# A four-layer graph network on one core: the attention's rows of -e_i go through a DRAM scratch, and the orders are laid out anew

**Profiler page.** One profiled execution on the slowest core, in us unless ns is written; L12 is line 12 of the kernel. 1 busy time (PEld: TensorE's weight loads), 2 busy tenths in 40 slices (PEclk: granted clock), 3 DMA queues, 4 the chain that ended last, 5 costly groups with the idle time before them and its releaser, 6 DMA issues. The chain is left out here.

```text
span 882.7 us, 22629 instructions
## 1 busy us (share of the span) xinstructions
PE 809.8 (92%) x8265; PEld 721.6 (82%) x8296; DVE 765.8 (87%) x1852; ACT 476.6 (54%) x1012; POOL 382.3 (43%) x333
## 2 busy tenths in 40 slices
PE   0579899999999999999999999999999999999834
PEld 0569789999898989899898989899898989988624
DVE  3747589999989899999999899998999899898966
ACT  0444556566565756566565756566565746545431
POOL 3223243635535454635535454634535454625232
PEclk9889999999999999999999999999999999999967
DMA  6110101002020201102020201102020200000000
GB/s 169 60 60 3 60 1 61 2 2 73 1 73 2 74 1 21 54 1 74 1 74 1 74 1 23 52 2 74 1 74 1 73 2 14 2 1 14 1 13 25
DMA packets 29112, 29.02 MB, mean 33 GB/s; under 512 B 2302, under 2 KB 20682, under 8 KB 28874
## 3 DMA queue, kind: packets, MB, share of 16 engines
q1 hardware_dynamic: 29002, 27.58, 10.1%
HBM read 23.38 MB, written 4.19 MB: 31 GB/s over the span
## 5 line engine op out<-in xcount | busy, mean ns | idle before, releaser
L1773 DVE SCALAR_TENSOR_TENSOR S<-nei,hx,adj_on 128x512 bf16<-128x512 f32 x256 | 185.2, 787 | 8.2 <-ACT nei L762 7.4
L1052 PEld LDWEIGHTS psum<-g,aT 128*128 128x128 f32 x1024 | 121.2, 195 | 13.8 <-issue 13.3
L1052 PE MATMUL psum<-g,aT 128*128 128x128 f32 x1024 | 121.7, 278 | 1.7 <-DVE g L1575 1.5
L1299 PEld LDWEIGHTS psum<-gp,S 128*128 128x128 bf16 x3072 | 100.7, 98 | 16.5 <-issue 11.4
L485 POOL TENSOR_TENSOR ln_rs<-ln_ve,half_pow 128x4 f32<-128x4 f32 x64 | 71.8, 1122 | 96.3 <-DVE ln_ve L1517 93.7
L1299 PE MATMUL psum<-gp,S 128*128 128x66 bf16 x3072 | 105.8, 195 | 7.6 <-DVE S L1773 5.1
L548 POOL TENSOR_TENSOR gp<-gf,gp 128x1056 bf16<-128x1056 f32 x16 | 35.3, 2206 | 135.1 <-ACT gp L783 135.1
L954 PE MATMUL psum<-c_hi,w_hi 128*128 128x258 f32 (+1 forms) x272 | 81.6, 300 | 0.0
L956 PE MATMUL psum<-c_hi,w_lo 128*128 128x258 f32 (+1 forms) x272 | 76.7, 282 | 0.0
L955 PE MATMUL psum<-c_lo,w_hi 128*128 128x258 f32 (+1 forms) x272 | 76.4, 281 | 0.0
L568 POOL TENSOR_TENSOR fm<-ue,fm 128x512 f32<-128x512 f32 x16 | 24.4, 1526 | 105.0 <-DVE ue L1816 104.9
(11 more groups left out here) (235 smaller groups left out, 2298.3 us busy)
## 6 DMA issues: line engine op xcount, KB each, us to landing
a_nat<-in_adj_dram SPq DMA_DIRECT2D x16, 1024.0 KB, 6.1
x_in<-in_x_dram SPq DMA_DIRECT2D x16, 256.0 KB, 6.2
out_dram<-fm SPq DMA_DIRECT2D x16, 256.0 KB, 2.3
ker_kadj<-in_L_gnn_conv_w_dram SPq DMA_DIRECT2D x1, 1088.0 KB
rz<-in_L_gnn_w_ih_dram SPq DMA_DIRECT2D x1, 384.0 KB
gf<-in_L_gnn_w_hh_dram SPq DMA_DIRECT2D x1, 192.0 KB
q<-in_L_gnn_W_dram SPq DMA_DIRECT2D x2, 64.0 KB, 5.5
aB<-in_L_gnn_a_dram SPq DMA_DIRECT2D x1, 128.0 KB
```

The costliest lines, as they stand in the source:

```text
L1052: ins = pe.matmul(bank(at)[:, t * P:(t + 1) * P], aT[b][:, j, t * P:(t + 1) * P], g[:, j, :], start=(j == 0), stop=(j == T - 1), skip_grou ...
L1299: ins = pe.matmul(dst, S[i % 2][:, j, tn * P:(tn + 1) * P], gp[p][:, j, i, :, :].rearrange("p s c -> p (s c)"), start=(j == 0 and p == 0), ...
L1773: ins = dve.scalar_tensor_tensor(out=S[i % 2][:, j, :], in0=nei[:, i, :], scalar=hx[:, j, D + i:D + i + 1], in1=adj_on[b][:, j, :], op0=AL ...
```

**Timings so far.**

| | before |
|---|---|
| median of 3 runs | 886.21 us (885.92 to 888.04) |
| profiled execution, its own time | 884.51 us |
| its span in the trace | 882.7 us |
| PE (TensorE matmul) busy | 809.8 us, 92% |
| DVE (VectorE) busy | 765.8 us, 87% |
| ACT (ScalarE) busy | 476.6 us, 54% |
| POOL (GpSimd) busy | 382.3 us, 43% |
| DMA | 29.02 MB, mean 33 GB/s |
| granted TensorE clock, mean | 0.976 of full speed |

**Computes.**

```python
def _L3_gnn_ref(x, adj, W, a):                      # x [16, 512, 128], adj [16, 512, 512]
    h = einsum('bni,io->bno', x, W)                 # -> [b, head, n, 32]
    e_i = einsum('bhnd,hd->bhn', h, a[:, :32])
    e_j = einsum('bhmd,hd->bhm', h, a[:, 32:])
    e = e_i[:, :, :, None] + e_j[:, :, None, :]
    e = where(e > 0, e, 0.2 * e)
    e = where(adj[:, None] > 0, e, -9e15)
    return einsum('bhnm,bhmd->bhnd', softmax(e, -1), h)   # heads side by side

x = x + L0(relu(layernorm(x)))                      # normalised adjacency, 128x128 weight
x = x + L1(relu(layernorm(x)))                      # the same kind, with alpha * identity
x = x + L2(relu(layernorm(x)))                      # convolutions, exp(-distance) messages, GRU
x = x + L3(relu(layernorm(x)))
```

**Change tried.** The row products, their PSUM banks, their four ScalarE copies and the VectorE step `split_ei` go, and so do their set-up constants. `do_ei` becomes four transposes of the 8 columns of `hx` (e_j and e_i of 4 heads) that the product with `wx` has already made, ScalarE takes 8 rows of the result with its sign turned, and the sync engine stores four of the rows (8 KB) to a DRAM tensor and loads each head's row of 2 KB back to all 128 partitions. The PSUM banks of most steps and the order of the steps on TensorE, ScalarE, VectorE and GpSimd are written anew, with the waits that follow from the banks; the arithmetic of the other steps is as it was.

```diff
+    row_dram = nc.dram_tensor("row_dram", [GRAPHS, HEADS, N], F32, kind="Internal").ap()
...
-        eh = sb("eh", [P, N], F32R)
+        eh = sb("eh", [2 * HEADS, N])
...
+            def rows_out(q):
+                sp.wait_ge(eh_ok, q + 1)
+                sp.dma_start(row_dram[q], eh[HEADS:2 * HEADS, :]).then_inc(rows_stored, 16)
+
+            def rows_in(q, i):
+                sp.wait_ge(rows_stored, 16 * (q + 1))
+                if past(q):
+                    sp.wait_ge(S_ok, 4 * (q - 1) + i + 1)
+                else:
+                    sp.wait_ge(set_dve, SET_DVE)
+                sp.dma_start(nei[:, i, :], row_dram[q, i].partition_broadcast(P)).then_inc(nei_ok[i], 16)
+
             def turn(g):
                 if there(g - 3):
                     store(g - 3)
                 if there(g + 2) and past(g + 2):
                     next_graph(g + 2)
+                if there(g - 1):
+                    rows_out(g - 1)
+                    rows_in(g - 1, 0)
+                    rows_in(g - 1, 1)
+                    rows_in(g - 1, 2)
+                    rows_in(g - 1, 3)
...
             def take_ei(q):
                 act.wait_ge(ei_lin, q + 1)
-                act.wait_ge(ei_rows, 4 * q)
+                act.wait_ge(rows_stored, 16 * q)
                 act.wait_ge(mx_ok, q)
-                act.activation(eh[:, :], bank(EI_BANK), ACT.Copy).then_inc(eh_hi_ok, 1)
-
-            def take_rows(q, i):
-                act.wait_ge(ei_rows, 4 * q + i + 1)
-                act.wait_ge(S_ok, 4 * q)
-                act.activation(nei[:, i, :], bank(ROW_BANK[i]), ACT.Copy).then_inc(nei_ok, 1)
+                act.activation(eh[:, :], bank(EI_BANK)[0:2 * HEADS, :], ACT.Identity, scale=-1.0).then_inc(eh_ok, 1)
...
             def do_ei(q):
-                pe.wait_ge(hT_ok[3], q + 1)
-                pe.wait_ge(bf_ok, 2 * q)
-                pe.matmul(bank(EI_BANK), w_ei[:, :], hT[3][:, :], start=True, stop=True, skip_group_check=True
-                          ).then_inc(ei_lin, 1)
+                pe.wait_ge(hx_ok, 2 * (q + 1))
+                for t in range(T):
+                    ins = pe.transpose(bank(EI_BANK)[0:2 * HEADS, t * P:(t + 1) * P], hx[:, t, D:WX], ident[:, :])
+                ins.then_inc(ei_lin, 1)
...
-            def do_rows(q, i):
-                if i == 0:
-                    pe.wait_ge(eh_ok, q + 1)
...
-                pe.matmul(bank(ROW_BANK[i]), sel[:, i, :], eh[:, :], start=True, stop=True, skip_group_check=True
-                              ).then_inc(ei_rows, 1)
...
-            def split_ei(q):
-                dve.wait_ge(eh_hi_ok, q + 1)
-                dve.tensor_tensor(eh[32:64, :], bank(EI_BANK)[32:64, :], eh[32:64, :].bitcast(F32), ALU.subtract
-                                  ).then_inc(eh_ok, 1)
...
             def masks(q, i):
-                dve.wait_ge(nei_ok, 4 * q + i + 1)
+                dve.wait_ge(nei_ok[i], 16 * (q + 1))
```

The orders are long lists of steps. Three moves in TensorE's turn stand for them: the first two transposes of the adjacency now close the turn before, for the graph after next; `do_ei` comes behind both parts of `do_hx` and ahead of the long convolution run of pieces 0 to 6; the fourth distance product comes behind the convolution. Cut to these:

```diff
-                if there(g + 1):
-                    turn_a(g + 1, 0)
-                    turn_a(g + 1, 1)
...
-                    do_ei(g - 1)
-                    do_hx(g - 1, 1)
...
                 if there(g - 1):
+                    do_hx(g - 1, 0)
+                    do_hx(g - 1, 1)
...
+                    do_ei(g - 1)
+                if there(g):
+                    do_conv2(g, range(0, 6))
...
+                if there(g):
+                    do_dist(g, 3)
+                    do_gru_h(g, 2)
                 if there(g + 1):
                     linear(1, g + 1)
-                if there(g):
-                    do_gru_h(g, 1)
+                if there(g + 2):
+                    turn_a(g + 2, 0)
+                    turn_a(g + 2, 1)
```

More of the change, by code:

```diff
@@ L50, in build_gnn @@
         psum = ctx.enter_context(nc.psum_tensor("psum", [P, 8, N], F32))
[L51 to L64, removed]
+        A_BANK = (4, 0, 1, 1)
+        H_BANK = (6, 1, 7, 5)
+        LIN_BANK = (5, 1, 7)
+        AGG_BANK = (1, 4)
+        S_BANK, CONV1_BANK = 6, 2
+        ODD_BANK, EVEN_BANK = 5, 6
+        DIST_BANK = (2, 0, 2, 3)
+        NMP_BANK = 3
+        GRU_BANK = (1, 7, 2, 5)
+        HX_BANK = (5, 7)
+        EI_BANK, GUARD_BANK, MEAN_BANK = 7, 4, 6
+        ALL_BANK = (7, 4)
+        HEAD_BANK = (4, 3, 1, 0)
         def bank(i):
@@ L298, in build_gnn @@
         ei_lin = sem("ei_lin")
-        eh_hi_ok = sem("eh_hi_ok")
         eh_ok = sem("eh_ok")
-        ei_rows = sem("ei_rows")
-        nei_ok = sem("nei_ok")
+        rows_stored = sem("rows_stored")
+        nei_ok = [sem(f"nei_ok{i}") for i in range(HEADS)]
         mx_ok = sem("mx_ok")
@@ L595, in turn @@
                     residual2(g - 1)
-                if there(g - 3):
-                    finish(g - 3)
+                if there(g):
+                    norm(2, g)
+                if first(g + 1):
+                    norm_powers()
                 if there(g + 1):
@@ L608, in turn @@
                 if there(g + 1):
+                    scale_y0(g + 1)
+                if there(g):
+                    kernel_adj(g, 1)
+                if there(g - 2):
+                    fallback(g - 2)
+                if there(g + 1):
                     norm(1, g + 1)
                 if there(g):
[L611 to L615, removed]
+                    kernel_adj(g, 2)
+                if there(g - 1):
+                    weigh_f(g - 1)
                 if there(g):
-                    kernel_adj(g, 2)
                     kernel_adj(g, 3)
                 if there(g - 1):
-                    weigh_f(g - 1)
+                    mean_col(g - 1)
             run(turn)
@@ L809, in turn @@
             def turn(g):
+                if first(g):
+                    weights_hi(1)
+                if there(g + 1):
+                    take_aT(g + 1, 0)
+                    take_aT(g + 1, 1)
                 if there(g - 1):
@@ L828, in turn @@
                     gates(g - 1, 3)
+                if first(g):
+                    weights_hi(2)
+                if there(g - 1):
                     new_gate(g - 1)
-                if there(g - 2):
-                    take_mean(g - 2)
                 if there(g + 1):
[L833 to L841, removed]
+                    take_aT(g + 1, 2)
                 if there(g - 2):
@@ L860, in turn @@
                     take_aT(g + 1, 3)
+                if there(g):
+                    take_h2_hi(g)
+                    take_hT(2, g)
+                if there(g - 2):
+                    take_head(g - 2, 1)
+                    take_head(g - 2, 2)
+                    take_all(g - 2, 1)
                 if first(g):
@@ L884, in turn @@
                 if there(g):
+                    sums_hi(g)
                     exps(g, 0)
-                    relu_msg(g)
+                if there(g - 1):
+                    take_hx(g - 1, 0)
+                    take_hx(g - 1, 1)
+                if there(g):
                     exps(g, 1)
@@ L889, in turn @@
                     take_ei(g - 1)
-                    take_hx(g - 1, 0)
-                    take_hx(g - 1, 1)
+                if first(g + 1):
+                    weights_hi(0)
+                if there(g):
+                    exps(g, 2)
+                if there(g - 1):
+                    exp_e(g - 1)
                 if there(g + 1):
@@ L961, in turn_a @@
                 if j == 0:
[L962 to L963 removed]
+                    if there(q - 3):
+                        pe.wait_ge(z_ok, q - 2)
+                    elif there(q - 2):
+                        pe.wait_ge(y1_ok, q - 1)
                     elif past(q):
[L965 removed]
+                        pe.wait_ge(aT_ok, 4 * q - 3)
                     if first(q - 1):
[L967 removed]
+                        pe.wait_ge(set_dve, 9)
+                    if first(q - 2):
+                        pe.wait_ge(set_dve, 11)
                 if j == 1:
                     if there(q - 2):
[L970 removed]
+                        pe.wait_ge(ker_ok, 4 * q - 6)
                     elif past(q):
[L972 removed]
+                        pe.wait_ge(aT_ok, 4 * q - 2)
                 if j == 2:
                     if there(q - 2):
[L975 removed]
+                        pe.wait_ge(q2_ok, 4 * q - 7)
                     elif past(q):
[L977 to L979 removed]
+                        pe.wait_ge(g1_ok, q)
                 if j == 3:
[L981 removed]
+                    pe.wait_ge(aT_ok, 4 * q + 3)
                 for t in range(T):
@@ L989, in turn_h @@
                 if i == 0:
-                    pe.wait_ge(aT_ok, 4 * q + 1)
-                if i == 1:
[L992 to L999, removed]
+                    if there(q - 3):
+                        pe.wait_ge(meanh_ok, q - 2)
+                    elif there(q - 2):
+                        pe.wait_ge(u_part, 2 * (q - 1))
+                    elif past(q):
+                        pe.wait_ge(hT_ok[0], q)
+                    if first(q - 1):
+                        pe.wait_ge(set_dve, 10)
```

(236 more changed lines are left out.)

218 lines of the change are left out of this document (74 added, 144 removed).

**Estimate beforehand.** TensorE was taken to set the turn, about 48.6 us, with VectorE close behind at 45.5. A saving of 2.0 us in each of 16 turns, 32 us, gave 886.2 - 32 + 1, about 855 us, range 837 to 873 us.

**Effect.** The kernel needs nearly the same time, 0.47% less.

The changed kernel takes 881.83 us (median of 6 runs, 880.85 to 883.16) against 885.98 us before: the ratio is 0.9953, 95% interval 0.9938 to 0.9969, or 4 us faster where 31 us were forecast. The profiled execution has a span of 880.4 us, before 882.7 us, which is 2.3 us of those 4.

What follows compares the result with a forecast made beforehand.

Steps and rivals of the forecast that it cites:

- TensorE sets the turn before: Steady turns before the change: TensorE, busy 397.3 of 400 us, sets a turn of about 48.6 us; VectorE 45.5.
- The change frees 44 us of TensorE, 2.8 us a turn: TensorE: row products 36.9 us and the e_i/e_j product 16.3 go, transposes of 9.0 come; net 44.2 us.
- VectorE's floor falls to 44.8 us: VectorE loses 0.7 us a turn; against TensorE's 45.5, mutual waits make a turn of about 46.6 us likelier.
- the rival: New order and banks make TensorE wait over 3 us a turn more, giving 892 us; chance of slower 0.06.
- Ramp and drain are unchanged: Start and end of the kernel: taken as unchanged, save 1 to 4 us for the last graph's masks.
- The trip through DRAM is hidden: Store and load of the rows: hidden in steady turns; the last graph's masks may pay 1 to 4 us.
- TensorE's term: The work taken from TensorE over the whole kernel: 44.2 us net, 2.8 us a turn.

**Why the prediction was wrong.**

**The main cause.** Taking work from TensorE handed the pace to VectorE, and VectorE had no room: its busy time didn't fall by the 0.7 us a turn of the step it lost but rose from 46.5 to 47.1 us, because more of its short steps now run against a GpSimd instruction and stand still until that ends, and its waits stayed, some 2.9 us a turn (50.0 - 47.1). So the steady turn didn't shorten (49.7 us before, 50.0 after), where 2.0 us a turn were forecast. Two interventions show the cause. With a quarter of VectorE's mask work left out the changed kernel takes 864.96 us in place of 881.83; with VectorE's program untouched and three GpSimd products cut to 4 columns it takes 862.30 us. The same cut of the masks in the kernel before leaves its turn at 49.7 us, since there TensorE still sets it; its 7 us (886.92 to 880.07 us) come from the drain.

Point by point:

- *TensorE sets the turn before.* Right: 99.3% busy, and less work for VectorE doesn't shorten the turn. But the turn is 49.7 us, not 48.6: 48.6 is what the whole run gives, from the first to the last of 16 copies that come once a turn, (847.3 - 117.8) / 15, and the last two of these turns, in the drain, are only 46.1 and 38.7 us long.
- *The change frees 44 us of TensorE, 2.8 us a turn.* The first step that failed: it is oversized. Matmuls are pipelined, so the busy time of a row counts tails that the next one overlaps. By starts in the kernel before's timeline, which follows, a row product holds TensorE for 388.76 - 388.42 = 0.34 us, where its record has 0.50:

```profile
388.42 0.50 PE L1245 MATMUL psum<-eh,sel 128*128 128x512 f32 x1
388.76 0.60 PE L983 MATMUL psum<-ident,a_nat 128*128 128x128 f32 x4
```

  Three of the four of a turn step over 0.31 to 0.34 us and one over 0.63, 1.6 us together; the product for e_i steps over 0.85, the four transposes in the changed kernel over 0.35: 2.1 us a turn. And the turn in which TensorE is full again, in the changed kernel with short GpSimd products, is 48.3 us at 99.4%, only 1.4 us under the 49.7 of before. So even with VectorE out of the way the steady part could give 16 x 1.4 = 22 us, not 32; of the 0.7 us a turn between 2.1 and 1.4 the place is known, not the reason: from start to start TensorE's other products, the same ones as before, take 0.8 us a turn more in that kernel, those that read `ker_kadj` 0.3 of it.
- *VectorE's floor falls to 44.8 us, and 1.1 us a turn is enough for the two to wait for each other.* Wrong, and the costliest step. It took busy time as fixed work, where one 4-element step is 0.15 us or 1.17 us long by what GpSimd does beside it, and it left out VectorE's own waits, over 3 us a turn in the kernel before (400 - 374.5 over 8 turns). With the row products replaced by the trip through DRAM, but the banks and the order of the steps left as they were, VectorE is busy 47.1 us of a 49.2 us turn, and the kernel takes 882.99 us (the profiled execution, of which these turns are, 878.23); so this holds in either order.
- *The new order may only add waits.* That was the rival, put at over 3 us a turn. It is there in part: the turn is 50.0 us in the new order and 49.2, in its fastest execution, in the old one with the same trip through DRAM, and TensorE waits 1.45 us a turn at two places in the new one. What it gives back is at the ramp, where the first graph's attention starts 4.3 us earlier than in the kernel before; the medians of the two orders are 1.2 us apart.
- *Ramp and drain are unchanged.* Wrong by little, but it is all that the kernel gained: against the kernel before, the start-up ahead of the first graph's attention is 4.3 us shorter and the end 1.3 us.
- *The trip through DRAM is hidden.* Right, the last graph's masks included, for which 1 to 4 us were allowed: a broadcast of 256 KB lands in 3.7 us, no mask waits for one, and without 15 of the 16 trips the kernel takes 881.67 us, the same.

The sum: of the 32 us forecast, some 10 us never were there (TensorE's term). The other 22 are held back by VectorE, its stalls and the waits around it, and the turns lose 3.3 us more; relieving VectorE brings 17 or 19.5 us back, as the two relieved kernels at 865 and 862 us show. The 4 us that the kernel did gain are the ramp and the drain, which the forecast put at nothing. So that it came out faster, as forecast, is luck: the steady turn, which was to give the whole gain, became longer.

**What to carry to other kernels.**

When one engine is at 99% and the next at 93%, the second has not 7% of room: add its waits to its busy time before calling the difference a gain, and try on the cheap what happens when the second is relieved as well. Where one VectorE step of 16 elements takes 1.2 us in one kernel and 0.17 in another, look at what GpSimd runs in that same microsecond, and count such stalls as movable, for better or worse, by any new order. Price a TensorE step by the distance from its start to the next start, not by its busy time, and read a turn from a step that comes once a turn, away from ramp and drain.

**What the runs showed that I had not expected.**

- Cutting GpSimd's three products of 1.3 us to 4 columns was worth 19.5 us to a kernel in which GpSimd is busy 45% of the time, no less than leaving out a quarter of VectorE's largest group of steps (16.9 us).
- GpSimd's subtraction `gp<-gf,gp` takes 2.69 us in the changed kernel and 2.21 before, on the same shape. Why stays open.
- A row of 2 KB read by 128 partitions from DRAM, four times a graph, took nothing from the other engines: the DMA share is 0.17 in place of 0.11, no wait in the changed kernel is put down to it, and without it the time is the same (881.67 us).
